# Set-up and weight rounding reordered in a one-core kernel of attention and a top-1 expert layer: bias rows, x first, and Wo turned and folded with the gate columns in one step

## The chip, the cores and the metric

The kernel runs on 1 core of one Trainium2 chip. The metric is the device time of one execution in microseconds (us): median 189.77 over 3 runs (189.45 to 191.87).

## What is computed

x has 8 images of 16 by 16 pixels with 256 channels, 2048 tokens in all, in fp32. An axial attention over rows and columns of each image comes first, then a top-1 expert layer with 8 experts of capacity 256. Cut to what matters:

```python
q = einsum('bhwd,ed->bhwe', x, Wq) + bq      # x: layer norm of the input; k and v alike
r_qk = einsum('bhwd,bhkd->bhwk', q, k) - gw[0] * _dist(w)     # gw = 1 / (2 sigma^2)
c_qk = einsum('bhwd,bgwd->bwhg', q, k) - gw[0] * _dist(h)
out = softmax(r_qk) @ v + softmax(c_qk) @ v
x = x + einsum('bhwd,ed->bhwe', out, Wo) + bo
# experts, on t = layer norm of x, 8 experts, capacity 256
logits = t @ wg;  gates = softmax(logits);  idx = argmax(gates)
h = relu(di @ w1[e]);  eo = h @ w2[e]         # di: the rows that chose expert e
out = x + gate * eo
```

## The kernel before

The program is written out by hand for five engines (TensorE, VectorE = DVE, ScalarE = ACT, GpSimd = POOL, SyncE = SP). Each engine runs its own list strictly in order; semaphores tie the lists together.

**Set-up.** The weights are folded first: A = Wq'Wk (`fold_a`, in PSUM bank q), the gate columns of the centred gate weights `wgc` times Wo (`fold_logits`), Wo turned by four transposes, and Wv times the turned Wo with those columns (`fold_values`, into banks_v; ACT rounds it to `m_high`, DVE takes the rest to `m_low`). Bias rows come out of `fold_biases`, after two small POOL operations have spread the bias columns (`bv_wide`, `bo_wide`). DVE makes the masks that hold the distance terms in `masks()` (lines 1097 to 1108): it waits for the table (`const_in`) and for `rows_in`, which counts the transfers of `sigma_sb` (one value, spread to 128 partitions) and `bo_sb` (bo spread to 128 partitions). Both are issued by POOL on its own DMA queue, right after `bq_sb`.

**Attention.** Images i = 0 to 7, software-pipelined. For each: DVE takes statistics of x (`first_norm` by group), POOL computes rstd and nmr, ACT normalises to `xn` (line 878), PE transposes it (line 620), ACT rounds the transpose to `xT_high` (line 888), DVE takes the rest, `xT_low` (line 1084). PE makes queries from these (lines 601, 602, 608: every product in three passes, high by high, and the two mixed ones), ACT and DVE split them to `qT_high` and `qT_low`, PE makes scores, DVE adds the masks and takes the maxima (line 1138), ACT takes exponentials (line 912). `values(i)` follows on PE and needs `m_low`. Between these ACT rounds the first expert's w1 (line 931).

**Experts.** For each of the experts: ACT rounds w1 and w2 to their high parts (lines 931 and 937), DVE takes the low part of w1 (line 1293), POOL that of w2 in two halves (`split_w2`, line 547), except one half for the first and the last expert, which DVE takes (line 1272). PE runs `hidden(e + 1)` ahead of `expert_out(e)`; the latter waits for both halves of w2's low part. POOL also takes the rstd of the gathered rows (`slot_rstd`, lines 554 and 556, behind ACT's sums of squares, line 1003) and issues the scatter of the results (line 564). The loads of w2 for the next expert wait for the low parts of the present one (line 408).

Of the kernel before, what the change touches and what calls it, by code (L numbers as in the profile page):

```python
# [113 lines left out]
def build(nc, x, Wq, bq, Wk, bk, Wv, bv, Wo, bo, sigma, wg, w1, w2, tables_in, eye, tokens, slots, out):  # L114
# [4 lines left out]
    with ctx:  # L119
# [105 lines left out]
        ps_wgsum, ps_qbias, ps_obias, ps_ow = bank_pT[:, 0:E], ps_o[:, 1, MW:MW + DC], ps_o[:, 1, 0:D], ps_o[:, 1, D:VW]  # L225
        ps_wo_wgc = ps_o[:, 0, 0:DC * EXTRA].rearrange("p (a b) -> p a b", a=DC)
# [112 lines left out]
        def _(sp):  # L339
# [91 lines left out]
        def _(pool):  # L431
# [3 lines left out]
            with nc.allow_non_contiguous_dma(reason="bias columns of 128"):  # L435
# [12 lines left out]
            for g in range(2):  # L448
                first_rstd(g)
# [924 lines left out]
```

## Time and profile before

| | before |
|---|---|
| median of 3 runs | 189.77 us |
| the profiled execution's own time | 189.87 us |
| its span in the profile | 188.1 us |
| PE busy | 173.4 us (92%) |
| DVE busy | 131.3 us (70%) |
| ACT busy | 112.9 us (60%) |
| POOL busy | 117.8 us (63%) |
| granted TensorE clock, as a share of full | 0.996 |

The span is the stretch that the profile covers; 1.8 us of the execution's own time lie around it. A busy share is an average over the stages; what a change in one stage is worth is read from the wait that ends last in that stage.

### The profile page before, as it was taken

Reading aid. Unit: us, or ns where it says so; the run is one execution under the profiler, and the core shown is the slowest. Engines: PE = TensorE matmul, PEld = TensorE weight load, DVE = VectorE, ACT = ScalarE, POOL = GpSimd, SP = SyncE. Lnnn points to the kernel's source line nnn. Section 1 sums busy time; section 2 is a strip of 40 time slices with the busy share of each in tenths; the row PEclk is TensorE's granted clock in tenths of the full one; section 3 lists DMA queues with packets and bytes.
Section 4 is the critical chain, followed back from the end, with each engine's and each line's share of the span. In section 5 each row is a group of like instructions: output and inputs, shape, how many; then the busy total and the mean of one; then the engine's idle time right before and its main releaser. Section 6 shows DMA issues by size and latency. Waiting matters only on the chain.

```text
span 188.1 us, 3855 instructions
## 1 busy us (share of the span) xinstructions
PE 173.4 (92%) x1344; PEld 165.8 (88%) x1344; DVE 131.3 (70%) x391; ACT 112.9 (60%) x271; POOL 117.8 (63%) x141
## 2 busy tenths in 40 slices
PE   7999997999999989789999999899999999999580
PEld 7978996999999977579999899799999999999570
DVE  0479999999889777664766573859959789443820
ACT  3349965696785857414646928872956929549000
POOL 5262794488785674676300986999397393883652
PEclk9999999999999999999999999999999999999998
DMA  5899997112312313853994255456767285071010
GB/s 170 205 366 364 287 292 275 47 58 73 101 60 70 103 58 121 256 224 106 292 374 170 76 175 204 161 166 255 251 223 254 43 323 161 3 211 59 3 68 28
DMA packets 23716, 31.67 MB, mean 168 GB/s; under 512 B 2584, under 2 KB 20505, under 8 KB 23696
## 3 DMA queue, kind: packets, MB, share of 16 engines
q1 hardware_dynamic: 20960, 26.38, 43.2%
q0 software_dynamic: 1648, 4.24, 6.7%
q10 hardware_dynamic: 1088, 0.79, 1.4%
q8 instruction: 11, 0.18, 0.4%
q14 instruction: 9, 0.07, 0.1%
HBM read 23.02 MB, written 8.55 MB: 168 GB/s over the span
## 4 chain that ended last, share of the span: by engine, by line
PE 73%; DVE 7%; ACT 6%; DMA 4%; POOL 3%; issue 3%; SPq 1%; POOLq 1%; ACTq 0%; DVEq 0%
PE banks_v L601 7%; PE banks_o L671 7%; PE banks_v L608 7%; PE banks_v L602 7%; DMA sl<-in_x 4%; PE bank_q L608 4%; PE bank_pT L601 4%; PE bank_pT L608 4%; PE bank_pT L602 4%; PE bank_q L601 3%; PE bank_q L602 3%; PE bank_s L608 3%; PE bank_s L602 3%; PE bank_s L601 3%; PE bank_xT L608 2%
## 5 line engine op out<-in xcount | busy, mean ns | idle before, releaser
L547 POOL TENSOR_TENSOR w_low<-w_in_sb,w_high 128x1024 fp32r<-128x1024 f32 x14 | 34.7, 2495 | 9.2 <-ACT w_high L937 9.1
L564 POOL DMA_INDIRECT out<-y,goal x16 | 19.9, 1243 | 7.4 <-issue 3.6
L671 PE MATMUL banks_o<-v_sb,pT 128*128 128x266 f32 x64 | 16.7, 398 | 1.1 <-ACT pT L899 0.8
L491 POOL DMA_INDIRECT slots<-row,slot x14 | 14.1, 1009 | 4.3 <-issue 4.1
L601 PE MATMUL banks_v<-w_high,h_high 128*128 128x256 f32 x64 | 16.0, 287 | 0.8 <-issue 0.8
L1293 DVE TENSOR_TENSOR w_low<-w_in_sb,w_high 128x1024 fp32r<-128x1024 f32 x12 | 15.9, 1324 | 1.1 <-ACT w_high L931 1.0
L937 ACT ACTIVATE w_high<-w_in_sb 128x1024 fp32r<-128x1024 f32 x16 | 16.3, 1050 | 0.1
L602 PE MATMUL banks_v<-w_high,h_low 128*128 128x256 f32 x64 | 15.7, 283 | 0.0
L554 POOL TENSOR_SCALAR var_g<-ss_g 128x2 f32<-128x2 f32 x8 | 2.3, 288 | 19.9 <-ACT pT L1003 13.0
L931 ACT ACTIVATE w_high<-w_in_sb 128x1024 fp32r<-128x1024 f32 x14 | 14.7, 1055 | 0.0
L601 PE MATMUL bank_pT<-w_high,h_high 128*128 128x256 f32 x56 | 14.0, 287 | 0.4 <-issue 0.4
L671 PEld LDWEIGHTS banks_o<-v_sb,pT 128*128 128x128 f32 x64 | 11.3, 189 | 3.1 <-ACT pT L899 1.0
L602 PE MATMUL bank_pT<-w_high,h_low 128*128 128x256 f32 x56 | 13.7, 283 | 0.0
L485 POOL TENSOR_TENSOR xb<-sl,obias 128x512 f32<-128x512 f32 x8 | 10.2, 1287 | 5.3 <-DVE e_col L1159 3.0
L601 PEld LDWEIGHTS banks_v<-w_high,h_high 128*128 128x128 f32 x64 | 12.2, 191 | 1.2 <-issue 1.0
L1023 ACT ACTIVATE h_high<-bank_xT 128x512 fp32r<-128x512 f32 x8 | 4.7, 593 | 13.4 <-PE bank_xT L608 13.4
L602 PEld LDWEIGHTS banks_v<-w_high,h_low 128*128 128x128 f32 x64 | 12.3, 192 | 0.0
L1282 DVE TENSOR_SCALAR xs<-sl 128x256 f32<-128x256 f32 x14 | 11.6, 866 | 0.0
L601 PEld LDWEIGHTS bank_pT<-w_high,h_high 128*128 128x128 f32 x56 | 10.7, 192 | 0.7 <-issue 0.7
L602 PEld LDWEIGHTS bank_pT<-w_high,h_low 128*128 128x128 f32 x56 | 10.7, 192 | 0.0
L601 PE MATMUL banks_v<-m_high,xT_high 128*128 128x274 f32 x32 | 10.2, 336 | 0.0
L919 ACT ACTIVATE v_sb<-banks_v 128x548 f32<-128x548 f32 x8 | 5.0, 628 | 7.8 <-PE banks_v L608 7.8
(246 smaller groups left out, 636.6 us busy)
## 6 DMA issues: line engine op xcount, KB each, us to landing
w_in_sb<-in_L_ffn_w SPq DMA_DIRECT2D x8, 1024.0 KB
w_in_sb<-in_L_ffn_w SPq DMA_DIRECT2D x16, 512.0 KB, 3.8
sl<-slots SPq DMA_DIRECT2D x9, 266.0 KB, 6.6
slots<-empty SPq DMA_DIRECT2D x8, 266.0 KB, 7.9
out<-row SPq DMA_DIRECT2D x7, 256.0 KB, 3.3
sl<-in_x SPq DMA_DIRECT2D x4, 256.0 KB, 7.4
sl<-in_x SPq DMA_DIRECT2D x2, 512.0 KB, 9.5
table_in<-in_tables SPq DMA_DIRECT2D x1, 294.0 KB, 6.4
```

What stands on the lines that cost most here:

```text
L485: nc.gpsimd.tensor_tensor(xb[i % 3][:, :, 0:D], x_sb[:, tiles(i), :], obias[:, None, :].to_broadcast([P, 2, D]), ALU.add).then_inc(xb_read ...
L491: nc.gpsimd.indirect_dma_start(slot_rows, bass.IndirectOffsetOnAxis(ap=slot_of(i)[:, t:t + 1].bitcast(u32), axis=0), row_of(i)[:, t, :], N ...
L547: nc.gpsimd.tensor_tensor(w2_low[e % 2][:, half, :], w2_in_sb[:, half, :], w2_high[e % 2][:, half, :].bitcast(f32), ALU.subtract).then_inc ...
L564: nc.gpsimd.indirect_dma_start(out_rows, bass.IndirectOffsetOnAxis(ap=goal[j][:, c:c + 1].bitcast(u32), axis=0), y[j][:, c, :], None, boun ...
L601: nc.tensor.matmul(out_ap, a_h, b_h, start=c == 0, stop=False)
L602: nc.tensor.matmul(out_ap, *second, start=False, stop=False)
L608: step = nc.tensor.matmul(out_ap, *third, start=False, stop=c == n - 1)
L671: step = nc.tensor.matmul(ps_o[:, t, 0:VW], pT[:, c, t * P:(t + 1) * P], v_sb[i % 2][:, c, 0:VW], start=c == 0, stop=c == 1)
L931: nc.scalar.activation(w1_high[e % 2][:, c, :], w1_in_sb[:, c, :], ACT.Copy).then_inc(w1_high_ready, 1)
L937: nc.scalar.activation(w2_high[e % 2][:, w2_half[h], :], w2_in_sb[:, w2_half[h], :], ACT.Copy).then_inc(w2_high_ready, 1)
L1282: step = nc.vector.tensor_scalar(xs[e % 2][:, t, :], sl[:, r, 0:D], sl[:, r, COL_MEAN:COL_MEAN + 1], None, ALU.add)
L1293: step = nc.vector.tensor_tensor(w1_low[e % 2][:, c, :], w1_in_sb[:, c, :], w1_high[e % 2][:, c, :].bitcast(f32), ALU.subtract)
```

## The change

- **Loads.** SP issues the first group of x before Wk. The column loads of bv and bo on SP's queue and of bq on POOL's (256 values each, scattered) go away. POOL issues three small loads instead, each two rows of 128 values, into six partitions of `pT`; PE transposes the six rows in one step (`ps_bias`), DVE copies the result to `bias_cols`. POOL issues `sigma_sb` and `bo_sb` only after the first two `first_rstd`.
- **First image.** DVE normalises the first tile of `xn` and ACT only the second, ahead of rounding A. PE transposes it right behind the sums for the gate.
- **Wo.** A tile `eye_wgc` holds gate columns, identity, gate columns. `turn_wo` multiplies each 128 by 128 block of Wo by 138 columns of it, which gives the transposed block and its share of the gate product; DVE adds the two shares after ACT's copy. It stands behind `query(0)`; `fold_logits` goes. `fold_values` moves behind `scores(0)` and `transpose_x(1)`.
- **DVE.** `masks()` comes before `first_norm(2)`, and `x_low(0)` before `first_norm(1)`.
- **Rounding of w2.** For the second expert ACT rounds the halves of w2 in the order 1, 0 and each before a piece of `hidden(1, ...)`, not behind them all. For the last expert ACT rounds both halves at once, ahead of the exponentials and squares, and POOL takes the low part before `slot_rstd`, not behind it.

```diff
+            load_x(0)
             sp.dma_start(wk_sb, matrix(Wk)).then_inc(weights_in, 16)
-            load_x(0)
...
-                for columns, b in ((bv_sb, bv), (bo_cols, bo)):
-                    sp.dma_start(columns[:, :], b.rearrange("(c p) -> p c", p=P)).then_inc(small_in, 16)
...
-                nc.gpsimd.dma_start(bq_sb[:, :], bq.rearrange("(c p) -> p c", p=P)).then_inc(bq_in, 16)
-            nc.gpsimd.dma_start(sigma_sb[:, :], sigma[None, :].to_broadcast([P, 1])).then_inc(rows_in, 16)
-            nc.gpsimd.dma_start(bo_sb[:, :], bo[None, :].to_broadcast([P, D])).then_inc(rows_in, 16)
+            for n, b in enumerate((bq, bv, bo)):
+                nc.gpsimd.dma_start(bias_rows_in[DC * n:DC * (n + 1), :], b.rearrange("(c p) -> c p", p=P)).then_inc(biases_in, 16)
...
             for g in range(2):
                 first_rstd(g)
+            nc.gpsimd.dma_start(sigma_sb[:, :], sigma[None, :].to_broadcast([P, 1])).then_inc(rows_in, 16)
+            nc.gpsimd.dma_start(bo_sb[:, :], bo[None, :].to_broadcast([P, D])).then_inc(rows_in, 16)
...
             split_w2(0, [0])
             slot_rstd(0)
-            split_w2(1, range(2))
+            split_w2(1, (1, 0))
...
             for e in range(1, E - 1):
-                slot_rstd(e + 1)
-                split_w2(e + 1, range(2) if e + 2 < E else [0])
+                if e + 2 < E:
+                    slot_rstd(e + 1)
+                    split_w2(e + 1, range(2))
+                else:
+                    split_w2(e + 1, [0])
+                    slot_rstd(e + 1)
                 scatter_y(e)
...
+            def turn_wo():
+
+                for m in range(DC):
+                    for c in range(DC):
+                        step = nc.tensor.matmul(ps_wo[c][:, m, :], wo_sb[:, c, chunk[m]], eye_with[c], start=True, stop=True)
+                step.then_inc(fold_wo, 1)
...
+            nc.tensor.transpose(ps_bias, bias_rows_in, ident_sb[0:3 * DC, 0:3 * DC]).then_inc(biases_turned, 1)
...
+            query(0)
             pe.wait_ge(wo_in, 16)
             pe.wait_ge(wgc_ready, 1)
-            fold_logits()
...
-            fold_values()
-
-
-            transpose_x(1)
-            scores(0)
+            turn_wo()
+
+
+            scores(0)
+            transpose_x(1)
+            fold_values()
             fold_biases()
...
+            normalised_x(0)
             act.wait_ge(fold_a, 1)
             nc.scalar.activation(a_high[:, :, :], ps_q, ACT.Copy, scale=-1.0).then_inc(a_high_ready, 1)
-            normalised_x(0)
...
             slot_exps(0)
-            hidden(1, [0, 1])
+            split_w2(1, [1])
+            hidden(1, [0])
+            split_w2(1, [0])
+            hidden(1, [1])
             gathered_T(2)
             hidden(1, [2, 3])
-            split_w2(1)
...
-                    split_w2(e + 1, [0])
+                    split_w2(e + 1)
                 slot_exps(e)
                 slot_squares(e + 1)
-                split_w2(e + 1, range(2) if e + 2 < E else [1])
+                if e + 2 < E:
+                    split_w2(e + 1)
...
-            first_norm(1)
+            x_low(0)
...
+            first_norm(1)
+            query_low(0)
+            dve.wait_ge(wo_ready, 1)
+            setup.done(nc.vector.tensor_copy(woT[:, :, D:VW], ps_wo[0][:, :, P:]))
+            nc.vector.tensor_tensor(woT[:, :, D:VW], woT[:, :, D:VW], ps_wo[1][:, :, 0:EXTRA], ALU.add).then_inc(wo_wgc_ready, 1)
+            masks()
             first_norm(2)
-            query_low(0)
-            masks()
```

On POOL, at the start of the program, before (the three DMA rows are loads; `rstd`, `nmr` and `std` belong to `first_rstd`):

```order
L436 DMA bq_sb<-in_L_conv_bq 128x2x1
L437 DMA sigma_sb<-in_L_conv_sigma 128x1
L438 DMA bo_sb<-in_L_conv_bo 128x256
L443 ISA
L443 TENSOR_TENSOR rstd<-var_eps,minus_half 128x2
L445 TENSOR_TENSOR nmr<-minus_mean,rstd 128x2
L446 TENSOR_TENSOR std<-var_eps,rstd 128x2
L443 TENSOR_TENSOR rstd<-var_eps,minus_half 128x2
```

The same place of the changed kernel:

```order
L441 DMA pT<-in_L_conv_bq 2x128
L441 DMA pT<-in_L_conv_bv 2x128
L441 DMA pT<-in_L_conv_bo 2x128
L446 ISA
L446 TENSOR_TENSOR rstd<-var_eps,minus_half 128x2
L448 TENSOR_TENSOR nmr<-minus_mean,rstd 128x2
L449 TENSOR_TENSOR std<-var_eps,rstd 128x2
L446 TENSOR_TENSOR rstd<-var_eps,minus_half 128x2
L448 TENSOR_TENSOR nmr<-minus_mean,rstd 128x2
L449 TENSOR_TENSOR std<-var_eps,rstd 128x2
L453 DMA sigma_sb<-in_L_conv_sigma 128x1
L454 DMA bo_sb<-in_L_conv_bo 128x256
```

The loads of sigma and bo have moved behind six operations that wait for DVE's statistics of two groups of x.

On DVE, around the masks, before (`decay<-sigma_sb` is the operation that waits for `rows_in`; the statistics of the third group of x stand ahead of this piece):

```order
L1093 SCALAR_TENSOR_TENSOR qT_low<-bank_q,qbias,qT_high 128x256 x2
L1100 COPY before<-table_in 128x8
L1102 TENSOR_TENSOR decay<-sigma_sb 128x1
L1104 RECIPROCAL decay<-decay 128x1
L1105 TENSOR_SCALAR decay<-decay 128x1
L1106 SCALAR_TENSOR_TENSOR mask_row<-table_in,decay 128x128
L1107 SCALAR_TENSOR_TENSOR mask_col<-table_in,decay 128x512
L1084 TENSOR_TENSOR m_low<-wgc,m_high 128x2x8
L1084 TENSOR_TENSOR xT_low<-bank_xT,xT_high 128x512
```

The same place of the changed kernel:

```order
L1113 TENSOR_TENSOR decay<-sigma_sb 128x1
L1115 RECIPROCAL decay<-decay 128x1
L1116 TENSOR_SCALAR decay<-decay 128x1
L1117 SCALAR_TENSOR_TENSOR mask_row<-table_in,decay 128x128
L1118 SCALAR_TENSOR_TENSOR mask_col<-table_in,decay 128x512
L1076 BN_STATS stats<-sl 128x6 x2
L1079 BN_AGGR mean_var<-stats 128x2 x2
L1085 TENSOR_SCALAR minus_mean<-mean_var 128x2
L1086 TENSOR_SCALAR var_eps<-mean_var 128x2
L1095 TENSOR_TENSOR m_low<-wgc,m_high 128x2x8
L1095 TENSOR_TENSOR xT_low<-bank_xT,xT_high 128x512
```

The statistics of the third group of x, and with them its rstd on POOL and its normalising on ACT, now stand behind the operation that waits for sigma and bo.

On POOL, at the end of the program, before (`w_low` is the low part of a half of the last expert's w2):

```order
L554 TENSOR_SCALAR var_g<-ss_g 128x2 [waits ss_g_ready]
L556 TENSOR_TENSOR rstd_g<-var_g,minus_half 128x2 [waits var_g_ready]
L547 TENSOR_TENSOR w_low<-w_in_sb,w_high 128x1024 [waits w2_high_ready]
L564 DMA out<-y,goal 2048x256 [waits goal_ready,y_ready0]
L564 DMA out<-y,goal 2048x256
```

The same place of the changed kernel:

```order
L552 TENSOR_TENSOR w_low<-w_in_sb,w_high 128x1024 [waits w2_high_ready]
L559 TENSOR_SCALAR var_g<-ss_g 128x2 [waits ss_g_ready]
L561 TENSOR_TENSOR rstd_g<-var_g,minus_half 128x2 [waits var_g_ready]
L569 DMA out<-y,goal 2048x256 [waits goal_ready,y_ready0]
L569 DMA out<-y,goal 2048x256
```

The low part no longer stands behind the wait for ACT's sums of squares.

## Rows read from the trace of the kernel before

**Rows 1.** Busy time by stage: stretch, length, busy (count) per engine, PE clock.

```profile
5.20:33.80 28.60, 26.75 (x195) 24.62 (x194) 24.50 (x99) 19.52 (x49) 16.45 (x30) 1.00 0.96 298
33.80:68.00 34.20, 34.20 (x272) 32.55 (x271) 30.39 (x137) 26.12 (x74) 24.85 (x39) 1.00 0.19 65
121.20:174.60 53.40, 53.36 (x444) 53.16 (x444) 37.89 (x58) 35.22 (x80) 37.44 (x29) 1.00 0.53 175
```

**Rows 2.** The chain that ended last, in order of time: start, us, what.

```profile
12.17 0.12 PE bank_q L601
...
16.03 1.08 ACT xn L878 x2
...
21.92 0.62 ACT xT_high L888
...
26.26 1.87 DVE minus_mean L1074
```

**Rows 3.** All engines over time, first 16 us: start, us, instruction [idle before].

```profile
5.33 0.75 DVE L1065 BATCH_NORM_STATS2 stats<-sl 128x6 f32<-128x256 f32 x2 [4.16 <-DMA sl<-in_x]
...
9.47 0.63 PE L620 MATMUL bank_xT<-ident,xn 128*128 128x128 f32 x4
9.55 0.75 DVE L1065 BATCH_NORM_STATS2 stats<-sl 128x6 f32<-128x256 f32 x2 [0.67 <-DMA sl<-in_x]
...
10.93 0.70 POOL L443 TENSOR_TENSOR rstd<-var_eps,minus_half 128x2 f32<-128x2 f32 x1 [3.05 <-DVE var_eps L1075]
...
11.71 0.20 POOL L445 TENSOR_TENSOR nmr<-minus_mean,rstd 128x2 f32<-128x2 f32 x1
...
12.71 1.96 PE L589 MATMUL banks_v<-woT,w_in_sb 128*128 128x266 f32 x8
...
12.98 0.84 ACT L893 ACTIVATE qT_high<-bank_q,qbias 128x256 fp32r<-128x256 f32 x2 [1.65 <-PE bank_q L608]
...
13.85 0.87 DVE L1093 SCALAR_TENSOR_TENSOR qT_low<-bank_q,qbias,qT_high 128x256 fp32r<-128x256 f32 x2 [0.57 <-ACT qT_high L893]
...
14.71 0.15 DVE L1102 TENSOR_TENSOR decay<-sigma_sb 128x1 f32<-128x1 f32 x1
...
15.54 0.60 ACT L888 ACTIVATE xT_high<-bank_xT 128x512 fp32r<-128x512 f32 x1 [0.21 <-PE bank_xT L620]
15.55 0.74 DVE L1107 SCALAR_TENSOR_TENSOR mask_col<-table_in,decay 128x512 f32<-128x512 bf16 x1
```

**Rows 4.** DMA issues: transfer, queue, count, KB, us from issue to landing.

```profile
slots<-row_last,slot_last POOLq DMA_INDIRECT x2, 2.9
bo_sb<-in_L_conv_bo POOLq DMA_DIRECT2D x1, 128.0 KB, 6.4
...
bq_sb<-in_L_conv_bq POOLq DMA_DIRECT2D x1, 1.0 KB, 5.0
sigma_sb<-in_L_conv_sigma POOLq DMA_DIRECT2D x1, 0.5 KB, 5.7
```

**Rows 5.** Waits of PE from 80 us on: who for whom, us, times, longest.

```profile
PE banks_o L601 <- POOL w_low L547: 2.0, 1, 2.0
PE banks_v L601 <- issue: 0.8, 1, 0.8
...
PE bank_pT L601 <- issue: 0.4, 1, 0.4
```

**Rows 6.** POOL over time, second and third expert.

```profile
103.24 4.88 POOL L547 TENSOR_TENSOR w_low<-w_in_sb,w_high 128x1024 fp32r<-128x1024 f32 x2 [9.14 <-ACT w_high L937]
...
116.31 4.79 POOL L547 TENSOR_TENSOR w_low<-w_in_sb,w_high 128x1024 fp32r<-128x1024 f32 x2
```

**Rows 7.** The last expert, all engines over time.

```profile
169.34 1.05 ACT L937 ACTIVATE w_high<-w_in_sb 128x1024 fp32r<-128x1024 f32 x1
...
172.92 1.23 DVE L1272 TENSOR_TENSOR w_low<-w_in_sb,w_high 128x1024 fp32r<-128x1024 f32 x1 [2.75 <-ACT w_high L937]
173.01 3.42 POOL L547 TENSOR_TENSOR w_low<-w_in_sb,w_high 128x1024 fp32r<-128x1024 f32 x1
```

More of the change, by code:

```diff
@@ L205, in build @@
         xn2_low = h_low[1][:, 0:2, :]
+        bias_rows_in = pT[0:3 * DC, 0, 0:P]
         place_row = bv_wide[:, :, :].rearrange("p a b -> p (a b)")
@@ L686, in counts @@
                 nc.tensor.matmul(ps[:, 1, :], ones[:, :], b[:, :], start=False, stop=True).then_inc(count_made, 1)
-            def fold_logits():
-                for d in range(DC):
-                    step = product(ps_wo_wgc[:, d, :], wo_sb, wgc, chunk[d], whole)
-                step.then_inc(wo_wgc_made, 1)
+            def turn_wo():
[3 more added lines that the diff above has]
+                step.then_inc(fold_wo, 1)
             def fold_values():
@@ L729, in _ @@
             step.then_inc(wgsum_made, 1)
-            pe.wait_ge(bq_in, 16)
+            pe.wait_ge(xn0_half_ready, 1)
+            transpose_x(0)
+            pe.wait_ge(bias_cols_ready, 1)
             for d in range(DC):
-                step = product(ps_qbias[:, d:d + 1], wk_sb, bq_sb[:, :].unsqueeze(2), chunk[d], whole)
+                step = product(ps_qbias[:, d:d + 1], wk_sb, bq_cols.unsqueeze(2), chunk[d], whole)
             step.then_inc(qbias_made, 1)
+            pe.wait_ge(a_ready, 1)
+            query(0)
             pe.wait_ge(wo_in, 16)
             pe.wait_ge(wgc_ready, 1)
-            fold_logits()
-            pe.wait_ge(eye_in, 16)
-            transpose_x(0)
-            for c in range(DC):
-                for m in range(DC):
-                    step = nc.tensor.transpose(ps_s[:, m, c * P:(c + 1) * P], wo_sb[:, c, m * P:(m + 1) * P], ident)
-            step.then_inc(fold_wo, 1)
-            pe.wait_ge(a_ready, 1)
-            query(0)
+            turn_wo()
+            scores(0)
+            transpose_x(1)
             fold_values()
-            transpose_x(1)
-            scores(0)
             fold_biases()
@@ L875, in normalised_x @@
                 wait(act, xT_made, i)
-                for t in range(2):
+                for t in range(1 if i == 0 else 0, 2):
                     r = 2 * i + t
@@ L948, in _ @@
             query(0)
+            act.wait_ge(fold_wo, 1)
+            nc.scalar.activation(woT[:, :, 0:D].rearrange("p m (c n) -> p m c n", c=DC), ps_woT, ACT.Copy).then_inc(wo_ready, 1)
             normalised_x(1)
@@ L1110, in _ @@
             first_norm(0)
+            dve.wait_ge(rstd_ready, 1)
+            nc.vector.tensor_scalar(xn[:, 0, :], x_sb[:, 0, :], minus_mean[:, 0:1], rstd[:, 0:1], ALU.add, ALU.mult).then_inc(xn0_half_ready, 1)
+            dve.wait_ge(biases_turned, 1)
+            nc.vector.tensor_copy(bias_cols[:, :], ps_bias).then_inc(bias_cols_ready, 1)
             dve.wait_ge(wgsum_made, 1)
```

42 lines of the change are left out of this document (23 added, 19 removed).

## The prediction

> **What bounds the kernel now.** I read the busy time by stage first. From 33.8 to 68 us (attention in its steady turn) and from 121.2 to 174.6 us (experts) PE has no idle time worth the name [rows 1]: a delay that reaches PE by 33.8 us is carried to the end whole, and so is a gain. Between 5.2 and 33.8 us PE lacks 1.85 us [rows 1], but there the chain of waits runs over ACT and DVE: ACT is busy without a gap from normalising the third tile pair (`xn` for image 2) at 16.03 to `xT_high` at 21.92, and DVE carries on behind it, up to an operation of 1.87 us at 26.26 [rows 2]. So the place that decides the front is the start of that ACT run. Behind it, PE's waits [rows 5] show three that a change to w2's rounding could remove: 0.4 and 0.8 us at the second and third expert (the releaser is given as issue), 2.0 us at the last one, for POOL's low part.
>
> **The change, back end first.**
>
> Second expert. POOL's low part of w2 starts at 103.24 after 9.14 us of idleness and ends at 108.1 [rows 6], which is when PE goes on after its 0.4 us. The new order rounds both halves about 6 us earlier, in gaps where ACT waits for PE. PE's wait goes: -0.4. POOL's queue behind it (scatter, `slot_rstd`) moves up too. In the third expert POOL began its low part at 116.31 and ended at 121.1 [rows 6], when PE goes on; it had waited for ACT's squares, and these for a rstd from POOL. With POOL free about 7 us earlier that loop opens, and the 0.8 us go as well: -0.8. What hides the moved roundings is ACT's idleness; if it were gone, they would cost 1.05 us each [rows 7] on h_high, which PE needs only an expert later.
>
> Last expert. POOL's `w_low` ran from 173.01 for 3.42 us, because `slot_rstd` stood ahead of it and DVE's half (1.23 us from 172.92) ran against it; two such halves take 4.79 without company, so 2.4 each [rows 6, 7]. ACT had finished the half at 169.34 + 1.05 = 170.4 [rows 7]. In the new order POOL runs 170.4 to 172.8, ACT's second half ends at 171.4, and DVE's half ends by 172.8 + 1.23 = 174.0 even if it must wait for POOL throughout. PE wants both at 176.5 - 2.0 = 174.5: -2.0, with 0.5 us to spare. The Trainium skill ("SBUF — State Buffer", section "SBUF: two separate sides") says DVE with two SBUF inputs and GpSimd exclude each other for whole instructions; the 3.42 against 2.4 agrees, and the sum above already takes that order.
>
> Back end together: -3.2.
>
> **The front.** x comes in front of Wk, so its statistics start about 0.9 us earlier than 5.33 [rows 3]. PE's product A is not affected: it starts behind the warm-up. `fold_logits` leaves the path and `xn` is ready before A is rounded, so PE transposes image 0 at about 8.1, not 9.47 [rows 3], and its query ends 1.5 us earlier: ACT rounds q at 11.45, not 12.98 [rows 3]. The three bias loads have until about 7.5, from issues at 1.3 to 2.5; a scattered one of 256 pieces took 5.0 [rows 4], so I put them at nothing.
>
> This gain is not carried. First bound: the fold of Wv. Before, ACT's `xT_high(1)` followed q's rounding by 15.54 - 12.98 = 2.56 us, as `fold_values` and its rounding ran while DVE was at work. Now `xT_high(1)` stands behind `m_high`, that behind `fold_values`, that behind `scores(0)` and `transpose_x(1)`: 0.87 (ACT q) + 0.87 (DVE q, 13.85) + 0.96 (8 products of scores at 0.12 [rows 2]) + 0.5 (transposes) + 1.96 (`fold_values`) + 0.5 (`m_high`) = 5.66 [rows 3], so 11.45 + 5.66 = 17.1. That is 1.6 us later than 15.54, by itself.
>
> Second and larger: the loads of sigma and bo. POOL issues them after the second `first_rstd`. DVE does `first_norm(1)` behind `x_low(0)` now, from about 10.2 and not 9.55, so POOL's rstd starts at 10.93 + 0.65 = 11.6 and its three operations end 1.1 us later, at 12.7. sigma is issued then, bo at 13.3. DVE reaches the masks at about 13.5 and stands until bo lands, at R. Nothing in the trace shows a load from this queue issued at that point, so I bound it: the quickest landing on POOL's queue is 2.9, the slowest bo's own 6.4 [rows 4]. R is between 16.2 and 19.7. sigma is now first in the queue, as bq was with 5.0; bq had twice the pieces, and before, bo landed 1.3 after sigma (6.4 against 5.7, issued one instruction of 0.6 later). I take R = 17.7, near the middle, as the other queue is as full there as at the start (DMA share 0.96 from 5.2 to 33.8 us [rows 1]). The Trainium skill ("DMA: Bandwidth & Descriptors", section "Anatomy of one DMA — SWDGE (gpsimd) path") has 2.0 us plus bytes over 436 per ns for such a load; for 128 KB that is an estimate of 2.3 us, R = 15.6, and a time of 190.2.
>
> Behind the wait on DVE are: the masks (decay at 14.71 to the end of the last at 16.29: 1.58), `first_norm(2)` to POOL's rstd (9.55 to 10.93: 1.38), rstd and nmr (10.93 to 11.91: 0.98) [rows 3], and then ACT's `xn` for image 2: R + 3.94. Before it was 16.03 [rows 2]. `x_low(1)`, image 0's maxima and `m_low` wait in the same queue and end before ACT wants them. From there the ACT run of 5.9 us and DVE behind it follow as before, so the shift is R + 3.94 - 16.03 = +5.6 at R = 17.7 (+4.1 at 16.2, +7.6 at 19.7). PE has done `scores(0)` and `fold_values` by then, but it is not the bound, so this gives nothing back. The 1.87 us DVE operation at 26.26 was held by a POOL operation; both shift together.
>
> **Sum.** 189.87 (profiled execution) - 3.2 + 5.6 = 192.3. The profiled execution is 0.1 above the median of 189.77, so no correction.
>
> **The rivals.**
>
> The wait is short. If bo lands at once the fold of Wv binds: +1.6 - 3.2, 188.3. For it: ACT and DVE need R + 3.94 below 17.6. Against it: that is R below 13.7, 0.4 us after the issue, and no landing in the trace is under 2.9. It could come near if DVE's and POOL's set-up ran over 1 us ahead of my reckoning. Chance 0.15, for 187 to 190.
>
> The front gains. If the 1.5 us of the earlier query were carried to 33.8, it would be 189.87 - 3.2 - 1.5 = 185.2, faster than before by over 2%. That needs both `rows_in` and `fold_values` off the path, decided by whether ACT's `xn` for image 2 starts before 14.6. I see nothing for it. Chance 0.07.
>
> The wait is long. With bo's own 6.4 or more, or if the bias loads on the same queue come after 7.5 and hold the first transpose, or if PE's idleness of about 3 us behind its first half of `query(1)` lets the granted clock fall (the stages here run at 1.00 without such a gap [rows 1]): R = 19.7 gives 189.87 - 3.2 + 7.6 = 194.3. Half a stage at a low clock would add about 1. Chance 0.28.
>
> The w2 order does not pay. If w2's load for the second expert came after ACT turns to it, PE's first products wait: the 1.2 us are lost, 193.5. It landed in under 6.2 us before; small, and inside the range.
>
> **How the numbers follow.** Forecast as derived, 190 to 193.6: 0.5. The range takes it, the long wait up to R = 20.5 (195.1), and the short one down to 188.4. Within 2% of 189.77 is 186.0 to 193.6, about what a measurement of this kernel can tell from no change: that is R up to 19.0. Slower by over 2%: the long case and a piece of the forecast's upper end, 0.3. Faster: 0.07.
>
> **What would show it.** In the changed profile: DVE's `decay<-sigma_sb` starts at 16 to 20 us after an idle time of 3 us or more that a DMA ends; ACT's `xn` for image 2 starts 3.9 us behind it; the steady attention turns start 4 to 7 us later; PE has no wait at the three experts named, and the stretch from the last `h_high` to the end is 2.0 us shorter. It is wrong if `decay` starts by 14 us, or if PE's first steady turn is no later than before: then the loads of sigma and bo land faster than any row here, or the run of ACT is not what binds. If PE still waits for `w_low` at the last expert, then DVE's half was the later one.

## The result, and the profile of the changed kernel

| | before | changed |
|---|---|---|
| median | 190.47 us (10 runs, 189.31 to 193.4) | 196.09 us (10 runs, 195.16 to 196.87) |
| the profiled execution's own time | 189.87 us | 196.01 us |
| its span | 188.1 us | 194.2 us |
| granted TensorE clock, share of full | 0.996 | 0.981 |

The ratio is 1.029, with a 95% interval of 1.025 to 1.034: the changed kernel is slower, and its time lies above the predicted range of 188.4 to 195.1. Ratios here and below leave out the executions of a kernel that lie over 1.5% above its fastest, so they are not always the quotients of the medians. The two profiled executions differ by 6.1 us. The stretch up to the experts lost 9.9 us, and the experts gave 3.8 back. The views below have the columns of rows 1 to 7; a row of busy time has the engines in the order PE, PEld (PE's weight loads), DVE, ACT, POOL, and its last three numbers are the granted clock, the DMA share and GB/s.

The chain that ended last, changed kernel; it answers to [rows 2]:

```profile
12.73 0.57 POOL sigma_sb L453
13.30 7.92 DMA bo_sb<-in_L_conv_bo
...
25.16 1.09 ACT xn L886 x2
...
31.14 0.49 ACT xT_high L896
...
35.21 1.99 DVE minus_mean L1085
...
43.02 1.90 PE banks_o L680 x8
```

The load of bo is now a link of the chain, 7.92 us long. `xn` for image 2 starts at 25.16 where it was 16.03, `minus_mean` at 35.21 where it was 26.26. The first steady turn of PE (8 products into `banks_o`) starts at 43.02, where the same chain of the kernel before has:

```profile
33.97 1.90 PE banks_o L671 x8
```

So +9.1 at ACT and +9.05 at PE.

All engines over time, changed kernel; it answers to [rows 3, 6, 7]:

```profile
8.18 0.64 PE L629 MATMUL bank_xT<-eye_wgc,xn 128*128 128x128 f32 x4
...
10.24 0.74 DVE L1076 BATCH_NORM_STATS2 stats<-sl 128x6 f32<-128x256 f32 x2
...
11.62 0.84 ACT L901 ACTIVATE qT_high<-bank_q,qbias 128x256 fp32r<-128x256 f32 x2 [2.07 <-PE bank_q L617]
...
12.67 0.64 POOL L453 DMA_DIRECT2D sigma_sb<-in_L_conv_sigma  x1
...
17.43 0.59 ACT L896 ACTIVATE xT_high<-bank_xT 128x512 fp32r<-128x512 f32 x1
21.25 0.16 DVE L1113 TENSOR_TENSOR decay<-sigma_sb 128x1 f32<-128x1 f32 x1 [6.71 <-DMA bo_sb<-in_L_conv_bo]
25.16 1.09 ACT L886 ACTIVATE xn<-sl,nmr,rstd 128x256 f32<-128x256 f32 x2 [7.14 <-POOL nmr L448]
...
106.28 4.79 POOL L552 TENSOR_TENSOR w_low<-w_in_sb,w_high 128x1024 fp32r<-128x1024 f32 x2 [2.33 <-ACT w_high L945]
...
178.64 2.41 POOL L552 TENSOR_TENSOR w_low<-w_in_sb,w_high 128x1024 fp32r<-128x1024 f32 x1 [1.67 <-ACT w_high L945]
...
179.53 2.60 DVE L1290 TENSOR_TENSOR w_low<-w_in_sb,w_high 128x1024 fp32r<-128x1024 f32 x1 [1.20 <-ACT w_high L945]
```

DVE stands 6.71 us for bo ahead of `decay`, and behind it stand the statistics for image 2; ACT's idle time of 7.14 us is the same wait, passed on through POOL's `nmr`.

The DMA issues, changed kernel; they answer to [rows 4]:

```profile
bo_sb<-in_L_conv_bo POOLq DMA_DIRECT2D x1, 128.0 KB, 7.9
...
sigma_sb<-in_L_conv_sigma POOLq DMA_DIRECT2D x1, 0.5 KB, 6.9
```

Waits of PE, changed kernel, the first rows of the list; they answer to [rows 5]:

```profile
PE bank_q L617 <- DVE xT_low L1095: 6.5, 2, 6.0
PE bank_s L617 <- DVE qT_low L1104: 1.3, 2, 1.1
```

A wait of 6.0 us for `xT_low(1)` is new; no row of the list names `w_low` or an issue at an expert any more. Busy time by stage, changed kernel; it answers to [rows 1]:

```profile
5.20:33.80 28.60, 22.29 (x138) 20.23 (x137) 17.89 (x69) 14.05 (x34) 11.10 (x19) 0.88 0.78 247
20.00:24.00 4.00, 0.00 (x0) 0.00 (x0) 2.57 (x12) 0.00 (x0) 0.00 (x0) 0.86 0.70 209
24.00:28.00 4.00, 3.20 (x14) 3.20 (x15) 3.93 (x19) 2.84 (x8) 1.77 (x4) 0.50 0.09 16
127.30:180.60 53.30, 53.30 (x448) 53.30 (x447) 38.75 (x59) 36.60 (x79) 34.74 (x27) 1.00 0.52 172
```

PE does nothing from 20 to 24 us, and behind that its granted clock stands at 0.50, the 1.2 GHz level. The experts' stretch is as full as before. PE's first product with an expert's weights starts at 92.48 (before: 82.62), 9.86 later, and the span is 6.1 longer: from there on 3.8 us were won. Between the first steady turn and that product 0.8 us more were lost: 0.4 over the last three steady turns (the last one starts at 79.59, before at 70.17), and 0.4 in a wait of PE for `h_high` at 90.39.

### The profile page after: what moved, and what is told of

Same layout as the page of the kernel before. It is cut to its first block, busy times and chain, and to the rows that moved or that the text cites. A ratio compares the mean times of both kernels' runs of the same rounds, so it can differ in the third digit from the quotient of the medians.

```text
span 194.2 us, 3854 instructions
## 1 busy us (share of the span) xinstructions
PE 176.1 (91%) x1341; PEld 168.2 (87%) x1341; DVE 134.9 (69%) x396; ACT 112.8 (58%) x270; POOL 114.3 (59%) x143
## 4 chain that ended last, share of the span: by engine, by line
PE 75%; DVE 9%; DMA 4%; ACT 4%; issue 3%; POOL 2%; POOLq 1%; DVEq 0%; ACTq 0%
PE banks_v L610 7%; PE banks_v L617 7%; PE banks_v L611 7%; PE banks_o L680 7%; DMA bo_sb<-in_L_conv_bo 4%; PE bank_q L617 3%; PE bank_s L617 3%; PE bank_q L610 3%; PE bank_s L611 3%; PE bank_q L611 3%; PE bank_s L610 3%; PE bank_pT L617 3%; PE bank_pT L610 3%; PE bank_pT L611 3%; PE bank_xT L725 2%
## 5 line engine op out<-in xcount | busy, mean ns | idle before, releaser
L552 POOL TENSOR_TENSOR w_low<-w_in_sb,w_high 128x1024 fp32r<-128x1024 f32 x14 | 33.6, 2413 | 4.0 <-ACT w_high L945 4.0
L569 POOL DMA_INDIRECT out<-y,goal x16 | 16.6, 1039 | 6.8 <-issue 3.5
L559 POOL TENSOR_SCALAR var_g<-ss_g 128x2 f32<-128x2 f32 x8 | 3.1, 394 | 26.5 <-ACT pT L1011 19.2
L945 ACT ACTIVATE w_high<-w_in_sb 128x1024 fp32r<-128x1024 f32 x16 | 16.2, 1050 | 0.0
L1311 DVE TENSOR_TENSOR w_low<-w_in_sb,w_high 128x1024 fp32r<-128x1024 f32 x12 | 14.7, 1221 | 1.5 <-ACT w_high L939 1.5
L446 POOL TENSOR_TENSOR rstd<-var_eps,minus_half 128x2 f32<-128x2 f32 (+1 forms) x6 | 4.9, 814 | 16.9 <-DVE var_eps L1086 16.9
L886 ACT ACTIVATE xn<-sl,nmr,rstd 128x256 f32<-128x256 f32 x15 | 8.2, 597 | 10.5 <-POOL nmr L448 10.5
L490 POOL TENSOR_TENSOR xb<-sl,obias 128x512 f32<-128x512 f32 x8 | 10.2, 1283 | 5.3 <-DVE e_col L1177 3.0
L617 PE MATMUL bank_q<-xT_low,a_high 128*128 128x256 f32 x32 | 7.3, 311 | 6.5 <-DVE xT_low L1095 6.5
L1300 DVE TENSOR_SCALAR xs<-sl 128x256 f32<-128x256 f32 x14 | 13.2, 981 | 0.0
L1031 ACT ACTIVATE h_high<-bank_xT 128x512 fp32r<-128x512 f32 x8 | 4.8, 596 | 13.8 <-PE bank_xT L617 11.4
L617 PEld LDWEIGHTS bank_q<-xT_low,a_high 128*128 128x128 f32 x32 | 5.3, 204 | 7.0 <-DVE xT_low L1095 6.9
```

The costliest lines, as they stand in the source:

```text
L490: nc.gpsimd.tensor_tensor(xb[i % 3][:, :, 0:D], x_sb[:, tiles(i), :], obias[:, None, :].to_broadcast([P, 2, D]), ALU.add).then_inc(xb_read ...
L552: nc.gpsimd.tensor_tensor(w2_low[e % 2][:, half, :], w2_in_sb[:, half, :], w2_high[e % 2][:, half, :].bitcast(f32), ALU.subtract).then_inc ...
L569: nc.gpsimd.indirect_dma_start(out_rows, bass.IndirectOffsetOnAxis(ap=goal[j][:, c:c + 1].bitcast(u32), axis=0), y[j][:, c, :], None, boun ...
L617: step = nc.tensor.matmul(out_ap, *third, start=False, stop=c == n - 1)
L945: nc.scalar.activation(w2_high[e % 2][:, w2_half[h], :], w2_in_sb[:, w2_half[h], :], ACT.Copy).then_inc(w2_high_ready, 1)
L1300: step = nc.vector.tensor_scalar(xs[e % 2][:, t, :], sl[:, r, 0:D], sl[:, r, COL_MEAN:COL_MEAN + 1], None, ALU.add)
```

## The experiments

Each kernel is told as an edit of the kernel before or of the changed one. The kernel before ran beside each group; its median was 191.74, 191.9 and 191.5 us there, and why it moves is the subject of a section below. That makes profiled spans (188.1 before, 194.2 changed) and distances inside one trace the sharper measure for a part of the change, as long as no fall of the clock sits in them. In the diffs a comment stands for the two issues of sigma and bo, and `...` for lines left out.

### The two rows early again

```diff
 # the changed kernel
+            # sigma_sb, bo_sb issued here, behind the three bias loads
             for g in range(2):
                 first_rstd(g)
-            # sigma_sb, bo_sb issued here
```

> The changed kernel with one thing undone: the loads of sigma and bo are issued by POOL right behind the three bias loads, not behind the second first_rstd. Theory (the wait for bo's landing on DVE is the loss): decay<-sigma_sb starts at about 13.7 with no idle time ended by a DMA, ACT's xn for image 2 follows xT_high(1), at about 17.9 and not 25.16, and the time is 196.1 - 7.2 = 188.9, within 1. Rival (the new set-up itself, with Wo turned by matmuls and fold_values behind the scores, is the loss): the time stays above 193.

Measured 188.73 us, ratio to before 0.990 (0.985 to 0.995), span 187.1. One execution of 430 us is left out. The same two issues, about 9 us earlier, are worth 7.1 us of span, as expected: this placing alone turns the change from a gain of 1.0 into a loss of 6.1. All engines over time:

```profile
3.69 0.56 POOL L443 DMA_DIRECT2D bo_sb<-in_L_conv_bo  x1
...
14.35 0.15 DVE L1113 TENSOR_TENSOR decay<-sigma_sb 128x1 f32<-128x1 f32 x1
...
17.46 0.61 ACT L960 ACTIVATE m_high<-banks_v 128x532 fp32r<-128x532 f32 x1 [2.84 <-PE banks_v L598]
...
18.45 1.09 ACT L886 ACTIVATE xn<-sl,nmr,rstd 128x256 f32<-128x256 f32 x2
```

bo needs 7.0 us here too, but from 3.69 it has landed by 10.7, before DVE comes to the masks. What is left is the fold of Wv: `xn` for image 2 at 18.45, 2.4 later than before, right behind `m_high` and `xT_high(1)`. The rival (the new set-up is the loss, above 193) is out.

### The same move in the kernel before

```diff
 # the kernel before
-            # sigma_sb, bo_sb issued here, behind the bq load
             for g in range(2):
                 first_rstd(g)
+            # sigma_sb, bo_sb issued here
```

> The kernel before with one part of the change alone: sigma and bo issued by POOL behind the second first_rstd, at about 12.1 and 12.7. Theory: bo lands 7.9 us after its issue, as in the changed kernel, at about 20.6; x_low(1) then starts at about 22.4 and not 16.3, and the time is 190.5 + 5.8 = 196.3, within 1.5. Rival (the load is slow in the changed kernel only because x and the other loads moved): bo lands by 17.5 and the time is under 193.5.

Measured 194.52 us, ratio 1.023 (1.013 to 1.033), span 192.7: the move is a loss of 4.6 without any other part of the change. It came out lower than expected (196.3 within 1.5), as bo, issued at 11.93, took 5.6 us and landed at 17.5. That is the landing which the rival named, with a time between the two (the rival had under 193.5). So with the same move, and with SP's queue as full (DMA share 1.01, 1.09 and 1.12 in the stretches of 4 us from 8 us on), the load took 2.3 us less than in the changed kernel; this part of its 7.9 us belongs to the rest of the change or to chance, and no run tells which. DVE, POOL and ACT over time:

```profile
17.58 0.16 DVE L1102 TENSOR_TENSOR decay<-sigma_sb 128x1 f32<-128x1 f32 x1 [2.83 <-DMA bo_sb<-in_L_conv_bo]
...
18.08 2.42 POOL L462 TENSOR_TENSOR w_low<-w_in_sb,w_high 128x1024 fp32r<-128x1024 f32 x1 [3.28 <-ACT w_high L931]
...
18.16 2.49 DVE L1106 SCALAR_TENSOR_TENSOR mask_row<-table_in,decay 128x128 f32<-128x128 bf16 x1
...
22.58 0.51 ACT L912 ACTIVATE e_col<-s_col,ntop 128x256 f32<-128x256 f32 x1 [4.58 <-DVE ntop L1141]
```

The wait for the DMA is 2.8 us, and the late masks then run into POOL's low part of w1: `mask_row`, 0.35 us elsewhere, takes 2.49, as long as POOL's operation beside it. Delay met contention that the early masks avoid. The path is another one than in the changed kernel, too: here `first_norm(2)` stands ahead of the masks, `xn` for image 2 starts at 15.97 as before, and what comes late are image 0's maxima, for which ACT stands 4.58 us. In the changed kernel the masks stand ahead of `first_norm(2)`, so the same wait holds image 2. Late loads with the old order of the two on DVE, in the changed kernel, were not run.

### What makes the load slow

```diff
 # the changed kernel
+            sp.wait_ge(rows_in, 32)
             sp.dma_start(w1_in_sb[:, :, :], w1_view[0]).then_inc(w1_in, 16)
```

SP holds back w1 and all its transfers behind it until sigma and bo have landed.

> The changed kernel, but SP holds back its load of the first expert's w1 and everything behind it (x from the fourth group on, tokens, the emptying of the slots) until sigma and bo have landed, so that no large transfer of SP's queue runs beside them. Theory A (the two small loads are slow because the 16 engines are full of SP's transfers): bo, issued at 13.3, lands by 17, under 4 us. Theory B (POOL's queue is slow at that point on its own): it lands at about 21 again. The time: under A decay starts 4 us earlier, 192 or a little more, as w1 and x come later.

One execution: 191.97 us, span 190.2. The DMA issues, then DVE and ACT over time:

```profile
bo_sb<-in_L_conv_bo POOLq DMA_DIRECT2D x1, 128.0 KB, 3.3
sigma_sb<-in_L_conv_sigma POOLq DMA_DIRECT2D x1, 0.5 KB, 2.8
```

```profile
17.39 0.16 DVE L1114 TENSOR_TENSOR decay<-sigma_sb 128x1 f32<-128x1 f32 x1 [2.10 <-DMA bo_sb<-in_L_conv_bo]
...
21.31 1.09 ACT L887 ACTIVATE xn<-sl,nmr,rstd 128x256 f32<-128x256 f32 x2 [2.55 <-POOL nmr L449]
```

bo is issued at 14.1 here and has landed by 17.4. With the other queue held back (DMA share 0.10 from 12 to 16 us) the same two loads, in the same order, take 3.3 and 2.8 us and not 7.9 and 6.9: theory A. So 4.6 of bo's 7.9 us are time beside SP's bulk transfers. Which ones: in the changed kernel w1, issued at 4.23, landed at 12.1, before bo's issue. Under way with bo are the last two groups of x (issued at 5.2 and 5.7, landed at 14.3 and 15.8) and the emptying of the slots, eight transfers of 266 KB issued between 9.6 and 15.9; from 13.3 to 21.3 us SP's queue moved 2.44 MB. `xn` for image 2 follows `decay` by 3.92, as the formula says. The Trainium skill ("DMA: Bandwidth & Descriptors", section "Anatomy of one DMA — SWDGE (gpsimd) path") gives about 2.3 us for such a load by its fit; this run, at 3.3, comes within 1 us of it. The 7.9 us beside SP's traffic do not agree with it, and the measurement decides.

### The clock behind the gap

```diff
 # the changed kernel
             fold_biases()
+            keep_warm(26, ps_pT)
             query(1)
```

It adds 26 products of a tile of ones on PE, whose result nobody reads.

> The changed kernel with 26 extra products of ones (128 by 128, fp32, into a bank that is free then) on PE between fold_biases and query(1), some 5.9 us of them, so that PE isn't idle while DVE waits for bo; their result isn't used. Theory (PE is not what binds there, so its low clock from 22.9 to 29 us costs nothing): the granted clock stays at 1.0, and the time stays within 0.5 of 196.1. Rival (the fallen clock costs): the time falls by 1 us or more.

Measured 195.46 us, ratio to before 1.030 (1.025 to 1.034), span 193.6. Busy time by stage:

```profile
20.00:24.00 4.00, 4.00 (x38) 4.00 (x37) 2.93 (x13) 0.00 (x0) 0.21 (x1) 1.00 0.61 183
24.00:28.00 4.00, 3.43 (x26) 3.02 (x25) 3.93 (x17) 3.18 (x8) 1.92 (x4) 1.00 0.13 42
```

The granted clock stays at 1.00. The gain of 0.6 us lies between the theory's 0.5 and the rival's 1, and is not clear of the spread: the changed kernel's own executions go down to 195.16, and its ratio to before, 1.029, is that of this run. Nor is it mostly the clock's: in this execution bo landed sooner, `xn` for image 2 starts at 24.82 and not 25.16 (0.34 sooner), and the first steady turn at 42.69 and not 43.02 (0.33 sooner). The low clock behind the gap cost nothing up to there, since ACT and DVE were the bound. The other 0.3 us fall between the steady turns at 64 and at 79 us, where both kernels have a clock of 1.00, and stay open.

### The order of w2's rounding alone

```diff
 # the kernel before; ACT's part, POOL's follows it
             slot_exps(0)
-            hidden(1, [0, 1])
+            split_w2(1, [1])
+            hidden(1, [0])
+            split_w2(1, [0])
+            hidden(1, [1])
             gathered_T(2)
             hidden(1, [2, 3])
-            split_w2(1)
...
-                    split_w2(e + 1, [0])
+                    split_w2(e + 1)
                 slot_exps(e)
                 slot_squares(e + 1)
-                split_w2(e + 1, range(2) if e + 2 < E else [1])
+                if e + 2 < E:
+                    split_w2(e + 1)
```

> The kernel before with only the new order of rounding w2 (second and last expert). Theory: PE's waits of 0.4, 0.8 and 2.0 us go and nothing comes in their place: 190.5 - 3.2 = 187.3, within 0.7. Rival (DVE or a late load of w2 takes a part back): 188.5 or more.

Measured 186.05 us, ratio 0.978 (0.968 to 0.988), span 184.1: 4.0 less, where the three idle rows sum to 3.2 [rows 5]. PE comes to the experts at the same moment (82.58 and 82.62). Then the second expert's output starts 0.74 earlier, the third's 1.76, the last's 3.9 (172.64 and 176.52). The rival (188.5 or more) is out, and the gain is above the theory's 3.2 within 0.7. So the three waits were worth 0.7, 1.0 and 2.1 us where PE's rows listed 0.4, 0.8 and 2.0. The weight loads' own idle times in the kernel before are nearer:

```profile
108.19 0.19 PEld L601 LDWEIGHTS bank_pT<-w_high,h_high 128*128 128x128 f32 x1 [0.66 <-issue]
...
121.17 0.19 PEld L601 LDWEIGHTS banks_v<-w_high,h_high 128*128 128x128 f32 x1 [1.00 <-issue]
```

### The two halves of that order apart

Only the last expert's part (ACT's list; POOL's follows it):

```diff
 # the kernel before
-                    split_w2(e + 1, [0])
+                    split_w2(e + 1)
                 slot_exps(e)
...
```

> The kernel before with the new order of w2's rounding for the last expert alone. Theory: the last expert's 2.0 us wait of PE is what it removes, and the second and third expert keep their 0.4 and 0.8: the span is 188.1 - 2.0 = 186.1 and the time 2 to 2.5 under the kernel before. Rival (the last expert gives all of the 4.0 us that both parts together took off the span): span 184.5 or less.

Only the second expert's part:

```diff
 # the kernel before
             slot_exps(0)
-            hidden(1, [0, 1])
+            split_w2(1, [1])
+            hidden(1, [0])
+            split_w2(1, [0])
+            hidden(1, [1])
             gathered_T(2)
             hidden(1, [2, 3])
-            split_w2(1)
```

> The kernel before with only the second expert's part of the new w2 order (ACT's two roundings between the pieces of hidden(1), POOL in the order 1, 0). By the reading of the idle rows 1.2 us are gained (0.4 at the second and 0.8 at the third expert): 188.6 beside a median of 189.8 of the kernel before. By the reading of before_w2_order, where second and third came out 0.74 and 1.02 earlier, 1.76: 188.0. Both together with w2_last_only tell whether the two parts add up to the 4.0 of before_w2_order.

The first measured 187.92 us, ratio 0.984 (0.979 to 0.989); the second 189.16 us, ratio 0.992 (0.988 to 0.997). Their gains add up to 2.4%, and the whole order gave 2.2%, with intervals of 0.5% and more on each. The traces are sharper, as both are read from PE's first product with an expert's weights. With the first half the span ends 103.24 us behind it, before 105.48: 2.24 less. With the second half the third expert's output starts 36.84 us behind it, before 38.58: 1.74 less. Together 3.98, and the whole order has 3.96 less: the two halves add up. In times the second half is worth less than its trace says: its four executions at a clock of 0.993 or more took 188.3 to 188.7 us, which is the 188.6 of the idle rows, and not the 188.0 of the other reading; the kernel before spreads too much beside them to decide it. Neither issue wait is in PE's list of the second half any more, at the second or the third expert, though only the second expert's roundings moved: the third's wait was indeed queued behind them. The profiled executions of both had a fall of the granted clock elsewhere, which bears on another question.

### Why the kernel before spreads over 4 us

Beside the kernels of this section and the last ones, in three groups, the kernel before took from 189.2 to 194.6 us, while `before_w2_order`, `before_rows_late`, `gap_kept_busy` and `mix` each stayed within 1.1 us, though with four executions each, and nine of `rows_early`'s ten within 0.9 us. Beside `w2_second_only`, 19 executions of it fall in three classes by granted clock: 0.994 to 0.996 in eight (189.35 to 190.9 us), 0.984 to 0.986 in eight (191.43 to 192.13), 0.975 to 0.977 in three (192.05 to 192.54). The clock is not all of it: in the other two groups executions at 0.975 to 0.978 took 191.96 to 194.6 us, and what makes these 2.6 us is open. The profiled executions of the two halves show where such a loss sits. First `w2_last_only`, whose front is that of the kernel before: PE over time, then busy time by stage.

```profile
9.34 1.06 PE L593 MATMUL banks_o<-wgc,w_in_sb 128*128 128x10 f32 x8 [1.24 <-DMA w_in_sb<-in_L_conv_Wo]
```

```profile
8.00:12.00 4.00, 2.42 (x18) 2.13 (x19) 2.10 (x10) 1.99 (x5) 1.04 (x4) 0.91 0.82 280
12.00:16.00 4.00, 4.00 (x19) 3.78 (x19) 1.86 (x9) 1.45 (x6) 2.18 (x5) 0.67 1.05 390
```

Wo landed after 7.5 us in that execution and not after 6.0, PE stood 1.24 us, and the granted clock fell behind it. Its `xn` for image 2 starts at 17.72, 1.7 later than in [rows 2]. Then `w2_second_only`, at the last expert, PE over time and busy time by stage:

```profile
174.41 0.36 PE L601 MATMUL banks_o<-w_high,h_high 128*128 128x256 f32 x1 [1.91 <-POOL w_low L547]
...
176.03 0.41 PE L601 MATMUL banks_o<-w_high,h_high 128*128 128x256 f32 x1
...
180.76 1.12 PE L608 MATMUL bank_pT<-w_low,h_high 128*128 128x256 f32 x8
```

```profile
172.00:176.00 4.00, 2.09 (x15) 1.91 (x14) 3.64 (x9) 0.00 (x0) 2.31 (x1) 0.90 0.00 0
176.00:180.00 4.00, 4.00 (x26) 4.00 (x25) 0.48 (x1) 0.00 (x0) 2.02 (x2) 0.67 0.15 51
```

Here the same 1.9 us wait for POOL's `w_low` that the kernel before always has was followed by products at 0.21 us each in place of 0.12. From the wait's end to the last group of products it took 6.35 us; in the kernel before (176.52 to 181.39, at a clock of 1.00) 4.87. That fall costs 1.5 us, and it is a matter of the execution. Two more runs put it to the test:

```diff
 # the kernel before
             step.then_inc(qbias_made, 1)
+            keep_warm(8)
             pe.wait_ge(wo_in, 16)
```

> The kernel before, plus 8 products of ones on PE (result not used) between the bias product and the wait for Wo. The trace of w2_last_only, whose front is that of the kernel before, showed Wo landing 7.5 us after its issue, PE idle 1.24 us for it, and the granted clock at 0.91 and 0.67 in the two stretches of 4 us from 8 and from 12 us; the kernel before, with Wo after 6.0, had no such wait and 1.00. Theory (the kernel before loses 2 to 4 us in those executions in which Wo lands late, mostly by the clock that falls in that wait): with the gap filled the clock stays at 1.00 and all runs lie between 189.5 and 191.5; the 8 products (about 0.93 us) cost 0 to 0.9. Rival (its spread of 189.2 to 194.6 has another source): the runs spread over 4 us as before.

> The kernel before itself, unchanged, for its trace on this chip. By the theory of the late Wo an execution above 191.3 has PE idle for Wo ahead of the product with the gate columns and a granted clock under 1.00 in the first 20 us, and one below 190.3 has neither. By the rival an execution above 191.3 shows its loss elsewhere.

With the wait for Wo filled the time is 192.3 us, ratio 1.007 (1.003 to 1.012). The theory's range (189.5 to 191.5) missed every execution, and the spread did not go: five executions at a clock of 0.992 to 0.994 (191.59 to 192.24), five at 0.985 to 0.988 (192.36 to 193.65), none at 0.977. The profiled one is of the second kind, and its fall is at the last expert:

```profile
176.00:180.00 4.00, 2.23 (x12) 2.27 (x13) 3.04 (x7) 0.00 (x0) 2.12 (x2) 0.76 0.02 4
```

So my theory was half of it at most: one of two places was filled, and one of the three classes did not come in ten executions. Beside it that class came in 3 of 19, so its absence can be chance. The 8 products cost more than the 0 to 0.9 expected, too: `xn` for image 2 starts at 16.85, 0.8 later, and the last expert's output 1.25 later. The kernel before by itself took 189.7 us at a clock of 0.993, and no stretch of 4 us up to 184 shows less than 1.00; that agrees with the theory's second half (below 190.3, no fall) and tests the first not at all. No execution of the kernel before above 191.3 was caught in a profile, so that both falls together make its third class is an inference from the counts.

### What could be kept

First, ACT's `xT_high(1)` and `xn` for image 2 ahead of `m_high`, to take the fold of Wv off the path:

```diff
 # rows_early
-            act.wait_ge(fold_m, 1)
-            # m_high from ps_v
             transposed_x(1)
             normalised_x(2)
+            act.wait_ge(fold_m, 1)
+            # m_high from ps_v
```

> As rows_early, and ACT rounds xT_high(1) and normalises image 2 before it rounds m_high (fold_values' result), not behind it. Theory (with the loads of sigma and bo early, ACT's wait for fold_values is the next loss, 1.4 to 2 us): ACT's xT_high(1) starts at about 15.7 and not 17.97, xT_high(2) about 1.4 earlier than 24.30, and the time is 188.7 - 1.4 = 187.3. Rival (x_low(1) and the maxima on DVE, or values(0) on PE, bind in its place): no change within 0.5.

Measured 188.99 us, ratio 0.989 (0.985 to 0.993), span 187.1: nothing gained. ACT over time:

```profile
15.32 0.60 ACT L896 ACTIVATE xT_high<-bank_xT 128x512 fp32r<-128x512 f32 x1 [1.05 <-PE bank_xT L629]
17.91 1.09 ACT L886 ACTIVATE xn<-sl,nmr,rstd 128x256 f32<-128x256 f32 x2 [2.00 <-POOL nmr L450]
...
24.28 0.59 ACT L896 ACTIVATE xT_high<-bank_xT 128x512 fp32r<-128x512 f32 x1
```

`xT_high(1)` comes 2.65 sooner, but `xn` for image 2 only 0.5, as it waits for `nmr` now: `first_norm(2)` stands behind the masks on DVE. Those 0.5 us pay for `m_high`, and `xT_high(2)` starts at 24.28 in place of 24.30. So DVE's order is a second bound just below the first.

Last, only those parts that the traces showed to pay, on the kernel before: the w2 order, x ahead of Wk, ACT's `xn` ahead of rounding A, PE's transposes of image 0 ahead of all that waits for Wo, DVE's `x_low(0)` ahead of `first_norm(1)`. Rows, bias columns, the turn of Wo and `fold_values` stay as before.

```diff
 # the kernel before with the w2 order
+            load_x(0)
             sp.dma_start(wk_sb, matrix(Wk)).then_inc(weights_in, 16)
-            load_x(0)
...
+            pe.wait_ge(eye_in, 16)
+            transpose_x(0)
             pe.wait_ge(bq_in, 16)
```

> The kernel before with the order of w2's rounding and these parts of the front: x's first group before Wk, ACT's xn ahead of rounding A, PE's transposes of image 0 ahead of the bias product and of fold_logits, DVE's x_low(0) ahead of first_norm(1). Wo is turned and folded as before, fold_values stays ahead of scores(0), and the loads of biases, sigma and bo stay as before. Theory (the front's earlier query is worth something if neither bo nor fold_values stands behind it): ACT's xn for image 2 starts at about 15.1 and not 16.0, and the time is 186.05 - 0.9 = 185.1. Rival (the start of image 2 hangs on x's later groups and the loads): 186 or more.

Measured 185.22 us (185.09 to 185.53), ratio 0.976 (0.971 to 0.980), span 183.2: as expected, and faster than both kernels. ACT over time:

```profile
15.04 1.08 ACT L882 ACTIVATE xn<-sl,nmr,rstd 128x256 f32<-128x256 f32 x2
...
20.93 0.60 ACT L892 ACTIVATE xT_high<-bank_xT 128x512 fp32r<-128x512 f32 x1
```

`xn` for image 2 starts 1.0 earlier than in [rows 2], and the first steady turn too (32.97 and 33.97); with the w2 order's 4.0 that is 5.0, and its span is 4.9 us shorter.

## Why the prediction was wrong, step by step

**The step that failed** is the one on R, bo's landing: "R is between 16.2 and 19.7", "I take R = 17.7, near the middle". bo was issued at 13.30, as worked out, and landed at 21.2, after 7.9 us and not 4.4. The mechanism and its place held; this term was mis-sized, and its upper bound with it. The bound was bo's own 6.4 us before, as if one row were the slowest case. The same 128 KB load took 6.2 to 7.0 us from its old place in six other traces (6.2 in `mix`, 7.0 in `before_w2_order`), 7.0 us from 3.69 in `rows_early` and 8.4 from the same place in the kernel with ACT's `xT_high(1)` ahead of `m_high`, 5.6 us from 11.93 in `before_rows_late`, and 7.7 us from 13.2 in `gap_kept_busy`. `bulk_held` shows that SP's transfers make 4.6 of the 7.9 us. The lower bound, 2.9 us, was a transfer for the last image, far from that traffic, and I gave it the same weight. The DMA share does not size the term: it was 1.09 and 1.12 beside the 5.6 us, 1.10 and 1.12 beside the 7.9, and 0.94 to 0.97 from 4 to 12 us beside the 8.4. What makes 7.9 of 5.6 stays open.

**The formula behind R** was right: `xn` for image 2 at R + 3.94, measured 3.91, and 3.92 in `bulk_held`. With R = 21.2 it gives 21.2 + 3.94 - 16.03 = +9.1; the steady turn moved by 9.05. 189.87 - 3.2 + 9.1 = 195.8, beside 196.01 measured. R carries 3.5 of the 3.7 us of error. That the rest is only 0.2 is luck: "a delay that reaches PE by 33.8 us is carried to the end whole" failed by 0.8, as 9.05 at the first steady turn had become 9.86 at the experts, and the back end gave 0.6 more than forecast. Of the 0.8, 0.4 us are PE's wait for `h_high` ahead of the first expert, in all five kernels with the changed front that were profiled and in none with the old one; I have no cause for it. The other 0.4, over the last steady turns, is absent in `gap_kept_busy` (0.1), so it can be one of the execution.

**Up to bo's issue** the working holds to 0.2 us: transposes 8.18 (8.1), ACT's query 11.62 (11.45), statistics 10.24 (10.2), sigma 12.67 (12.7), bo 13.30 (13.3). The bias loads took 4.6 to 4.8 us (5.0) and held nothing.

**The fold of Wv.** `xT_high(1)` at 17.43, forecast 17.1. In `rows_early` this chain is the bound: `xn` for image 2 2.4 us later than before, where I had put 1.6. That rival's time, 188.3, stands beside 188.73 measured, which is in part luck: its loss was 0.8 too small, and so was the back end's gain, by 0.6. The loss there is that the path of image 2 got longer, while the 1.5 us won on image 0's query went nowhere, as forecast.

**The back end** gave 3.8 us in the changed kernel and 4.0 alone, forecast 3.2. The waits vanished where predicted, with POOL sooner: its low part for the second expert starts 13.8 us behind the first product with an expert's weights (106.28 and 92.48), before 20.6 (103.24 and 82.62). DVE's half took 2.60 us in place of the 1.23 alone: it started inside POOL's 2.41 us and ended at 182.1 against the 181.05 of POOL's, so it ran behind it. The Trainium skill ("SBUF — State Buffer", section "SBUF: two separate sides") has the two exclude each other for a whole instruction; this trace agrees, and the forecast's order (POOL, then DVE's 1.23) gives 182.3. PE had no wait for either. The missing 0.6 to 0.8 us are mostly in the waits' sizes: PE's idle rows listed 0.3 and 0.2 less than the two short ones were worth, and 0.1 less than the long one.

**The rivals.** The long wait came, and longer than its case. Its part about the clock was right as to the fall (0.50 behind PE's gap, as [rows 1] has 1.00) and wrong as to the price: "about 1", measured 0.6 at most, and next to nothing up to the first steady turn. The front gained nothing, as expected; `mix` shows that it could, where neither rows nor `fold_values` are moved.

## What to carry to other kernels

Do not price a load by the one row of its old place, and do not take that row for an upper bound: beside SP's bulk the same 128 KB took 5.6 to 8.4 us in these kernels, and 3.3 without. If an engine stands for the landing, the range has to hold all of that. A small load issued on a queue of its own still shares the engines with the bulk, so what an early consumer waits for should be issued early enough to land unseen (here at 2.8 or 3.7 us, for a use at 14). Look also at what stands behind the wait in the engine's list: the wait for bo held image 0's maxima in one order and the whole of image 2 in the other. And an idle row of PE of 1 to 2 us in a full stretch can be worth more than it lists: in some executions it brings the clock down behind it.

## What the runs showed of the hardware

- 0.5 KB on POOL's queue took 6.9 us beside SP's bulk transfers and 2.8 without; 128 KB took 7.9 and 3.3. The traffic counts for 4.1 and 4.6 us, the size for 0.5 to 1.0. Beside traffic with a DMA share of 0.9 or more the 128 KB took from 5.6 us (`before_rows_late`) to 8.4 (`rows_early` with ACT's `xT_high(1)` ahead of `m_high`).
- A wait of 1.2 us (for Wo, `w2_last_only`) and one of 1.9 us (for `w_low`, `w2_second_only`) were each followed by a granted clock of 0.67 as the mean of a 4 us stretch, between the levels of 1.2 and 2.4 GHz; in the kernel before the same wait for `w_low` left it at 1.00. The second cost 1.5 us. A gap of 6 us in the changed kernel took it to 0.50 and cost next to nothing up to the next bound. Of the kernels whose profiled PE has neither wait, `mix` stayed within 0.5 us in four executions and `rows_early` within 0.9 in nine of ten; that the missing waits are the reason is an inference.
- DVE operations of 0.16 to 0.35 us took 2.2 to 2.5 us beside a POOL operation on two SBUF operands: `mask_row` 2.49 in `before_rows_late` beside one of 2.42, `gate_g` 2.19 in the kernel before beside one of 3.42, with which it ended. Operations moved past their old place meet such neighbours.
